# Attention steps of a cross-attention block moved against the feed-forward groups of a slot

## Chip, cores and metric

One core of a Trainium2 chip. The metric is device time in microseconds, from start to end of one execution.

## What is computed

One transformer block with cross-attention in float32, for 8 batches of 1024 rows of width 512 and a context of 64 rows per batch (16 heads of 32, feed-forward width 2048):

```python
q = _layer_norm(query, ln1_g, ln1_b)
qh = (q @ wq + bq).reshape(Bq, Sq, H, hd)
kh = (context @ wk + bk).reshape(Bq, Sc, H, hd)
vh = (context @ wv + bv).reshape(Bq, Sc, H, hd)
scores = jnp.where(allowed, jnp.einsum('bqhd,bkhd->bhqk', qh, kh) * scale, NEG_INF)
o = jnp.einsum('bhqk,bkhd->bqhd', jax.nn.softmax(scores), vh).reshape(Bq, Sq, Dm)
x = query + o @ wo + bo
h = _layer_norm(x, ln2_g, ln2_b)
return x + jax.nn.gelu(h @ w1 + b1, approximate=False) @ w2 + b2
```

## The kernel before

**Numbers in pairs.** Every float32 operand of a matmul is split into two float16 parts, "high" and "low", and a product is the sum of three matmuls: high by high, high by low, low by high. So each tile on its way to TensorE needs two steps: ScalarE writes the high part (a copy with a scale), then VectorE writes the low part, the difference (the helper `low`, L959 and L960, a scalar_tensor_tensor).

**Chunks and slots.** The 8192 rows are cut into 16 chunks of 512. Slot c computes the attention of chunk c and, interleaved with it, the feed-forward of chunk c - 1. Slot 0 has attention alone, slot 16 has feed-forward alone. `slots` (L424) calls each engine's `slot` in the same order, with slots 2 to 13 in a hardware loop of two slots a turn; even slots begin a new batch and mask their first tile. Each engine runs its own instruction stream strictly in the order written; semaphores join them.

**Feed-forward in groups.** A slot has 19 groups, each with two positions, or steps (2g and 2g + 1), 38 in all. In group g below 16 TensorE computes the hidden tile of unit g (L1557, 24 matmuls of 256 columns). ScalarE applies GELU to it (L881), GpSimd forms three sums or differences of its parts, the factors (L630 to L632), ScalarE writes their high part (L889, in group g + 1) and VectorE their low part (L960, `low(g)` below, in group g + 1), and in group g + 3 TensorE does the product (L1579, 21 matmuls of 256 columns: seven products of a scheme that saves one in eight). GELU of unit g + 2 waits for low(g), since there are two factor buffers; hidden group g + 2 waits for GELU g, since there are two banks. Units 0 to 7 belong to the first 256 rows of the chunk and units 8 to 15 to the second; both accumulate in the same four banks (`ff2_ps`). So after product 7 VectorE must drain the banks (`drain(0)`, six instructions at L1256, at the start of group 11) before product 8 may open them again, in the order bank 0, 1, 2, 3 (L1577), and after product 15 `drain(1)` follows at the end of VectorE's slot; the next slot's product 0 waits for it.

**Attention in steps.** What an engine does for the attention in a slot, and when, stands in `PLAN` (L59), a table from position to steps (kind, tile). TensorE runs group g as: hidden group g, steps of position 2g, product g - 3, steps of position 2g + 1. VectorE: drain(0) if due, steps of 2g, low(g - 1), steps of 2g + 1. ScalarE: GELU g, high part of unit g - 1, steps of 2g and 2g + 1. GpSimd: steps of 2g, sums of unit g, steps of 2g + 1. The kinds:

- Q: queries. TensorE multiplies by wq (L1301, 12 matmuls of 512 columns a step); the third step waits for ScalarE's copy of the first (L814), since there are two banks; VectorE splits the result (L1184, L1186).
- S, E, U, M, Z, L: scores (L1458), the exponential (L822), row sums and reciprocal (L1223, L1226), the multiplication on GpSimd (L617), high part of the probabilities (L831) and low part (L960 into `qT`). Behind L the DMA queue of SyncE moves each tile transposed (L504), and V waits for all four moves.
- V: values by probabilities (L1498), copied by ScalarE (L834) and VectorE. O: outputs (L1301 with wo), followed on VectorE by the residual (L1238) and the statistics of the second norm; R: its reciprocal root on GpSimd (L585); G and D: that norm applied (L949), its high part on ScalarE (L808) and its low part on VectorE (L956), then moved transposed by SyncE for the hidden groups of the next slot.
- N, r, A, C: the same for the first norm of the next chunk: statistics, root, applied and high part (A, L949 and L808), low part (C, L956). SyncE then moves it transposed into `act_T`, where Q of the next slot reads it. `norm_hl` has two buffers, so the high part of A2 waits until the tile of C0 has been moved, and that of A3 until C1's has (L805).
- b, B: biases added by GpSimd (L612, L622) early in the slot.

Slot 0 has a plan of its own. Slot 1 has `PLAN_SECOND` at its start and `PLAN_LATE` for the rest, which shifts the steps of PLAN with `later_in_second` (L93), because slot 1 also converts the weights w1 and w2: `conversions_at` (L381) gives the pieces of w1, four of which (0 to 3) are converted in slot 0 by `CONV_AT` and twelve in slot 1 by `W1_AT`; hidden group 4 of slot 1 waits for pieces 8 to 11.

Of the kernel before, what the change touches and what calls it, by code (L numbers as in the profile page):

```python
# [17 lines left out]
D = 512  # L18
KT = D // P
# [32 lines left out]
GROUPS = NJ + LAG  # L52
# [40 lines left out]
def later_in_second(position):  # L93
    return position if position < 7 else position + 4 if position < 23 else min(position + 6, 2 * GROUPS - 1)
# [16 lines left out]
W1_AT = {0: (4, 5), 1: (6, 7), 5: (8, 9), 6: (10, 11), 10: (12, 13), 11: (14, 15)}  # L111
# [9 lines left out]
CONV_AT = {16: (0, 1), 18: (2, 3)}  # L121
# [11 lines left out]
def cross_attention_block(nc, x, context, wq, wk, wv, bq, bk, bv, wo, bo,  # L133
# [5 lines left out]
    with ExitStack() as ctx:  # L139
# [3 lines left out]
        def sem(name):  # L143
            return ctx.enter_context(nc.semaphore(name))
# [186 lines left out]
        kv_ps = sem("kv_ps")  # L331
# [45 lines left out]
        conv_w1 = {}  # L377
# [3 lines left out]
        def conversions_at(c, position):  # L381

            n = CONV_AT.get(position, ()) if isinstance(c, int) and c == 0 else (
                W1_AT.get(position, ()) if isinstance(c, int) and c == 1 else ())
            return [CONV_Q + k for k in n]
# [323 lines left out]
        def _(act):  # L709
            def convert(n):  # L710

                src, scale, hi, lo = conversions[n]
                for piece in range(N1 // 2, N1):
                    if n == conv_w1[piece] - KT:
                        act.wait_ge(w2_lo_set, 8 * (piece - 1))
                nc.scalar.activation(hi, src, ACT.Copy, scale=scale).then_inc(conv_hi, 1)
# [141 lines left out]
            for n in range(CONV_K, CONV_Q):  # L858
                convert(n)
# [8 lines left out]
            def slot(c, par, attn, ff, batch, after=None):  # L868
                first = isinstance(c, int) and c == 0
                for g in range(GROUPS):  # L870
# [20 lines left out]
                    for position in (2 * g, 2 * g + 1):  # L891
# [5 lines left out]
                        for n in conversions_at(c, position):  # L897
                            convert(n)
# [12 lines left out]
        def _(dve):  # L911
# [233 lines left out]
            def aside(c, position):  # L1145
# [12 lines left out]
                for n in conversions_at(c, position):  # L1158
                    convert(n)
# [453 lines left out]
```

## Time and profile before

| | us |
|---|---|
| median of 3 runs | 2041.74 (2041.68 to 2043.87) |
| the profiled execution | 2039.22 |
| its span, first to last instruction | 2037.4 |
| TensorE busy, matmuls | 1805.2 |
| VectorE busy | 1405.4 |
| GpSimd busy | 1125.7 |
| ScalarE busy | 950.0 |
| mean granted TensorE clock | 0.948 of full |

The span and the times in the rows further down come from the one profiled execution, which lies 2.5 us under the median. A row of a timeline gives the start from the span's start, the length, the engine, the line of the kernel, the operation with output and inputs, the count, and in brackets how long the engine was idle before it and what released it. A matmul's end is modelled, so groups of matmuls overlap by a little: 24 matmuls of a hidden group are listed with 2.78 us and the next work starts 2.62 us after they do. A product of 21 is listed with 2.46 and takes 2.29.

### The profile page before, as it was taken

The numbers are of one execution on the slowest core, as the hardware profiler recorded it, in microseconds if no ns is written. First come the engines' busy times: TensorE is split into PE (matmuls) and PEld (weight loads), VectorE is DVE, ScalarE is ACT, GpSimd is POOL, SyncE is SP. The second block draws the span as 40 slices with busy tenths as digits, with TensorE's granted clock in tenths as the row PEclk, the third lists the DMA queues.
The fourth block names the chain that finished last, engine by engine and source line by source line (L and its number), as shares of the span: only waits on it lengthen the run. The fifth ranks groups of instructions, "written<-read, shape, count | busy, mean of one in ns | idle before, by whom it ended". The sixth has DMA issues, their size and how long they took to land.

```text
span 2037.4 us, 39392 instructions
## 1 busy us (share of the span) xinstructions
PE 1805.2 (89%) x15634; PEld 1366.5 (67%) x15634; DVE 1405.4 (69%) x1807; ACT 950.0 (47%) x1331; POOL 1125.7 (55%) x1149
## 2 busy tenths in 40 slices
PE   6657789899889999899998999899898999989998
PEld 3335657676667767666776766777676677757687
DVE  6887767667666766767677666777767676776734
ACT  6745525353453635435363543636344363634442
POOL 2666646365556636455563655556355654645563
PEclk9878889999999999999999999999899999999999
DMA  8520232313223230322413032231403223130310
GB/s 307 117 55 1 42 91 42 73 25 73 49 47 78 43 81 13 78 47 42 92 37 78 12 78 56 43 83 32 79 24 73 53 43 91 22 76 29 53 32 21
DMA packets 297842, 122.97 MB, mean 60 GB/s; under 512 B 271496, under 2 KB 271536, under 8 KB 297520
## 3 DMA queue, kind: packets, MB, share of 16 engines
q1 hardware_dynamic: 297648, 120.38, 26.4%
q8 instruction: 122, 2.00, 0.4%
q14 instruction: 72, 0.59, 0.1%
HBM read 36.07 MB, written 18.87 MB: 27 GB/s over the span
## 4 chain that ended last, share of the span: by engine, by line
POOL 38%; issue 34%; PE 14%; DVE 9%; ACT 2%; DMA 1%; DVEq 1%; SPq 1%; POOLq 0%; ACTq 0%
POOL arena L630 8%; POOL arena L631 8%; POOL arena L632 8%; PE ff_ps L1557 6%; PE ff_ps L1579 4%; POOL rstd L585 3%; POOL arena L617 3%; POOL x_sb L612 3%; PE at_ps L1301 3%; POOL arena L622 3%; DVE w_all L960 2%; DVE arena L960 1%; DVE arena L1256 1%; ACT arena L889 1%; DVE arena L1200 1%
## 5 line engine op out<-in xcount | busy, mean ns | idle before, releaser
L1579 PE MATMUL ff_ps<-w_all,arena 128*128 128x256 f16 x5376 | 682.1, 286 | 128.4 <-DVE arena L1256 65.2
L1557 PE MATMUL ff_ps<-arena,w_all 128*128 128x256 f16 x6144 | 715.7, 275 | 36.4 <-DVE w_all L960 26.2
L1579 PEld LDWEIGHTS ff_ps<-w_all,arena 128*128 128x128 f16 x5376 | 537.9, 102 | 242.8 <-issue 86.7
L1557 PEld LDWEIGHTS ff_ps<-arena,w_all 128*128 128x128 f16 x6144 | 604.8, 99 | 127.9 <-DVE w_all L960 27.3
L960 DVE SCALAR_TENSOR_TENSOR arena<-arena,scales 128x896 f16<-128x896 f32 x256 | 361.8, 1413 | 278.6 <-ACT arena L889 277.5
L630 POOL TENSOR_TENSOR arena<-arena 128x256 f32<-128x256 f32 x256 | 240.3, 939 | 538.5 <-ACT arena L881 538.5
L881 ACT ACTIVATE arena<-ff_ps,b1p,scales 128x256 f32<-128x256 f32 x512 | 260.7, 559 | 470.4 <-PE ff_ps L1557 320.9
L889 ACT ACTIVATE arena<-arena,scales 128x896 f16<-128x896 f32 x256 | 265.5, 1037 | 86.0 <-POOL arena L632 86.0
L585 POOL TENSOR_TENSOR rstd<-ve,minus_half 128x1 f32<-128x1 f32 x128 | 99.6, 778 | 265.6 <-DVE ve L932 265.5
L631 POOL TENSOR_TENSOR arena<-arena 128x256 f32<-128x256 f32 x256 | 237.4, 927 | 0.0
L808 ACT ACTIVATE norm_hl<-xhat 128x512 f16<-128x512 f32 x120 | 75.3, 629 | 320.5 <-DVE xhat L949 280.0
L632 POOL TENSOR_TENSOR arena<-arena 128x128 f32<-128x128 f32 x256 | 217.0, 848 | 0.0
L1256 DVE SCALAR_TENSOR_TENSOR arena<-ff_ps,scales,arena 128x512 f32<-128x512 f32 x192 | 143.9, 750 | 48.0 <-PE ff_ps L1579 42.3
L1301 PE MATMUL at_ps<-wo_hi,act_T 128*128 128x512 f16 x512 | 155.4, 379 | 13.4 <-DVE act_T L960 13.4
L1301 PE MATMUL at_ps<-act_T,wq_hi 128*128 128x512 f16 x496 | 147.7, 379 | 13.5 <-ACT arena L814 13.5
L617 POOL TENSOR_TENSOR arena<-arena,row_stats 128x1024 f32<-128x1024 f32 x64 | 121.9, 1915 | 43.1 <-DVE row_stats L1226 43.1
L956 DVE TENSOR_TENSOR norm_hl<-xhat,norm_hl 128x512 f16<-128x512 f32 x120 | 100.3, 845 | 27.1 <-ACT norm_hl L808 27.1
L1198 DVE TENSOR_REDUCE row_stats<-at_ps 128x16 f32<-128x1024 f32 x54 | 65.1, 1206 | 59.0 <-PE at_ps L1458 59.0
L960 DVE SCALAR_TENSOR_TENSOR qT<-arena,qT 128x1024 f16<-128x1024 f32 x62 | 104.3, 1720 | 1.7 <-ACT qT L831 1.7
L960 DVE SCALAR_TENSOR_TENSOR act_T<-at_ps,act_T 128x512 f16<-128x512 f32 x66 | 42.6, 686 | 85.7 <-ACT act_T L834 83.7
L1301 PEld LDWEIGHTS at_ps<-wo_hi,act_T 128*128 128x128 f16 x512 | 50.1, 98 | 76.5 <-DVE act_T L960 18.1
L1301 PE MATMUL at_ps<-wo_lo,act_T 128*128 128x512 f16 x256 | 97.0, 379 | 0.0
(171 smaller groups left out, 1675.7 us busy)
## 6 DMA issues: line engine op xcount, KB each, us to landing
x_sb<-in_x SPq DMA_DIRECT2D x64, 256.0 KB, 2.7
out_x<-arena SPq DMA_DIRECT2D x64, 256.0 KB, 2.2
w_all<-in_L_xattn_w SPq DMA_DIRECT2D x6, 1024.0 KB, 10.6
arena<-in_L_xattn_w SPq DMA_DIRECT2D x4, 1024.0 KB, 11.6
arena<-v_d SPq DMA_DIRECT2D x14, 128.0 KB, 2.7
arena<-in_ctx SPq DMA_DIRECT2D x1, 1024.0 KB, 5.5
arena<-in_L_xattn_wk SPq DMA_DIRECT2D x1, 1024.0 KB, 8.1
arena<-in_L_xattn_wq SPq DMA_DIRECT2D x1, 1024.0 KB, 7.5
```

What stands on the lines that cost most here:

```text
L585: nc.gpsimd.tensor_tensor(rstd[:, n:n + 1], ve[:, n:n + 1], minus_half[:, :], ALU.pow).then_inc(ln_rstd, 1)
L617: nc.gpsimd.tensor_tensor(pr, pr, rsum[:, t, :].unsqueeze(2).to_broadcast([P, HEADS, SC]), ALU.mult).then_inc(p_norm, 1)
L630: nc.gpsimd.tensor_tensor(f[:, 3:5], f[:, 0:2], f[:, 7:9], ALU.add).then_inc(g_sum, 1)
L631: nc.gpsimd.tensor_tensor(f[:, 5:7], f[:, 0:9:8], f[:, 1:8:6], ALU.subtract).then_inc(g_sum, 1)
L632: nc.gpsimd.tensor_tensor(f[:, 2], f[:, 1], f[:, 7], ALU.add).then_inc(g_sum, 1)
L881: last = nc.scalar.activation(factors[g % 2][:, at:at + HALF], ff1_ps[:, g % 2, odd * HALF:(odd + 1) * HALF], ACT.Gelu, bias=b1p[:, j:j + ...
L889: nc.scalar.activation(g_pair[u % NG][:, 0], factors[u % 2][:, FACTORS], ACT.Copy, scale=col(SG)).then_inc(g_hi, 1)
L960: nc.vector.scalar_tensor_tensor(lo, src, factor, hi, ALU.mult, ALU.subtract).then_inc(done, 1)
L1256: nc.vector.scalar_tensor_tensor(into, products, col(factor), into, ALU.mult, ALU.add).then_inc(out_set, 1)
L1301: last = nc.tensor.matmul(out_ap, s, m, start=(i == 0), stop=(i == n - 1))
L1557: last = nc.tensor.matmul(ff1_ps[:, g % 2, odd * HALF:(odd + 1) * HALF], s[:, k, cut], old[:, m, k, tokens], start=(odd == 0 and k == 0 an ...
L1579: last = nc.tensor.matmul(ff2_ps[:, bank, side * HALF:(side + 1) * HALF], pair[:, s, m * P:(m + 1) * P], w2_units[:, u % NU, m, a], start= ...
```

## The change

The table PLAN gets new positions. Queries go from position 7 to 6, so on TensorE ahead of product 0 in group 3. Z2 and Z3 go from 18 and 19 to 20 and 21, L2 and L3 from 19 to 23, so on VectorE behind drain(0). V goes from 23 and 24 to 27 and 28; the outputs and the second norm from 25 to 28 to 29 to 32. The next chunk's norm, A and C, goes from 29 to 32 to 33 to 36; its statistics N2 and N3 go from 28 to 33. Group 16, positions 32 and 33, is the one with the last high and low parts of factors, so that A and C come after those. `later_in_second` is adjusted: in slot 1 Q stays at 11, V and O stay where they are, Z2 and Z3 move by 2, L2 and L3 from 23 to 25, N2 and N3 from 34 to 35. Four pieces of w1 (4 to 7) get their high parts in slot 0 at position 24 on ScalarE and their low parts at position 0 of slot 1 on VectorE; before, both stood at positions 0 and 1 of slot 1. ScalarE gets one wait for them (`kv_ps`), since they overwrite the context's tiles.

```diff
--- before.py
+++ after.py
@@ -58,18 +58,18 @@
 
 PLAN = {
     0: [("b", 0)], 1: [("b", 1), ("B", 0)], 2: [("b", 2)], 3: [("b", 3), ("B", 1)], 5: [("B", 2)],
-    7: [("Q", 0), ("Q", 1), ("Q", 2), ("Q", 3)],
+    6: [("Q", 0), ("Q", 1), ("Q", 2), ("Q", 3)],
     8: [("S", 0)], 9: [("B", 3)], 10: [("S", 1)], 11: [("E", 0), ("E", 1)], 12: [("S", 2)],
     13: [("U", 0), ("U", 1), ("M", 0)], 14: [("S", 3), ("M", 1)],
     15: [("Z", 0), ("Z", 1), ("L", 0), ("L", 1), ("E", 2), ("E", 3)],
     16: [("U", 2), ("U", 3), ("M", 2)], 17: [("M", 3)],
-    18: [("Z", 2)], 19: [("Z", 3), ("L", 2), ("L", 3)],
-    23: [("V", 0), ("V", 1)], 24: [("V", 2), ("V", 3)],
-    25: [("O", 0), ("R", 0), ("O", 1), ("R", 1), ("G", 0), ("O", 2), ("R", 2), ("G", 1), ("D", 0), ("O", 3),
+    20: [("Z", 2)], 21: [("Z", 3)], 23: [("L", 2), ("L", 3)],
+    27: [("V", 0), ("V", 1)], 28: [("V", 2), ("V", 3)],
+    29: [("O", 0), ("R", 0), ("O", 1), ("R", 1), ("G", 0), ("O", 2), ("R", 2), ("G", 1), ("D", 0), ("O", 3),
          ("R", 3), ("D", 1)],
-    26: [("G", 2)], 27: [("D", 2), ("G", 3), ("N", 0), ("r", 0), ("N", 1), ("r", 1)],
-    28: [("D", 3), ("N", 2), ("r", 2), ("N", 3), ("r", 3)],
-    29: [("A", 0), ("A", 1), ("C", 0)], 30: [("C", 1), ("A", 2)], 31: [("C", 2), ("A", 3)], 32: [("C", 3)],
+    30: [("G", 2)], 31: [("D", 2), ("G", 3), ("N", 0), ("r", 0), ("N", 1), ("r", 1)], 32: [("D", 3)],
+    33: [("N", 2), ("r", 2), ("N", 3), ("r", 3), ("A", 0), ("A", 1), ("C", 0)],
+    34: [("C", 1), ("A", 2)], 35: [("C", 2), ("A", 3)], 36: [("C", 3)],
 }
 
 PLAN_FIRST = {
@@ -91,7 +91,7 @@
 
 
 def later_in_second(position):
-    return position if position < 7 else position + 4 if position < 23 else min(position + 6, 2 * GROUPS - 1)
+    return 11 if position == 6 else position + 4 if position < 23 else min(position + 2, 2 * GROUPS - 1)
 
 
 PLAN_LATE = {}
@@ -108,7 +108,10 @@
 SUMS_AT = {0: (2,), 2: (3,), 9: (4,), 11: (5,), 12: (6,), 13: (7,)}
 
 
-W1_AT = {0: (4, 5), 1: (6, 7), 5: (8, 9), 6: (10, 11), 10: (12, 13), 11: (14, 15)}
+W1_HIGH_AT = ({16: (0, 1), 18: (2, 3), 24: (4, 5, 6, 7)},
+              {5: (8, 9), 6: (10, 11), 10: (12, 13), 11: (14, 15)})
+W1_LOW_AT = ({16: (0, 1), 18: (2, 3)},
+             {0: (4, 5, 6, 7), 5: (8, 9), 6: (10, 11), 10: (12, 13), 11: (14, 15)})
 W2_POOL_AT = {0: 0, 2: 1, 5: 2, 7: 3, 10: 4, 12: 5, 14: 6, 16: 7}
 W2_AT = {2: 0, 4: 1, 7: 2, 9: 3, 12: 4, 14: 5, 16: 6, 18: 7}
 
@@ -118,7 +121,7 @@
 
 REDUCE_PE = {2: (0, 2), 3: (14, 15)}
 REDUCE_DVE = {2: (0, 1), 3: (14, 15)}
-CONV_AT = {16: (0, 1), 18: (2, 3)}
+
 VALUES_AT = 3
 VALUE_SCALES_AT = 1
 
@@ -378,10 +381,9 @@
         for n in range(N1):
             conv_w1[n] = convert_pieces(w1_raw[n], lambda k: gs2[:, k:k + 1], w1_pairs[:, n, 0], w1_pairs[:, n, 1])
 
-        def conversions_at(c, position):
-
-            n = CONV_AT.get(position, ()) if isinstance(c, int) and c == 0 else (
-                W1_AT.get(position, ()) if isinstance(c, int) and c == 1 else ())
+        def conversions_at(c, position, places):
+
+            n = places[c].get(position, ()) if isinstance(c, int) and c < 2 else ()
             return [CONV_Q + k for k in n]
 
         def unit_at(c, position):
@@ -710,6 +712,8 @@
             def convert(n):
 
                 src, scale, hi, lo = conversions[n]
+                if n == conv_w1[1] - KT:
+                    act.wait_ge(kv_ps, 2 * KT)
                 for piece in range(N1 // 2, N1):
                     if n == conv_w1[piece] - KT:
                         act.wait_ge(w2_lo_set, 8 * (piece - 1))
@@ -894,7 +898,7 @@
                                 step(c, par, kind, t)
                         if first and position == SCALES_AT + 1:
                             act.wait_ge(scales_ready[3], 1)
-                        for n in conversions_at(c, position):
+                        for n in conversions_at(c, position, W1_HIGH_AT):
                             convert(n)
                         if unit_at(c, position) is not None:
                             convert_unit(unit_at(c, position))
@@ -1155,7 +1159,7 @@
                     value_scales()
                 if isinstance(c, int) and c == 0 and position == SCALES_AT:
                     feed_forward_scales()
-                for n in conversions_at(c, position):
+                for n in conversions_at(c, position, W1_LOW_AT):
                     convert(n)
                 if unit_at(c, position) is not None:
                     convert_unit(unit_at(c, position))
```

## Rows read from the trace of the kernel before

**Rows 1.** Page, part 1: busy us of each engine (share), instructions.

```profile
PE 1805.2 (89%) x15634; PEld 1366.5 (67%) x15634; DVE 1405.4 (69%) x1807; ACT 950.0 (47%) x1331; POOL 1125.7 (55%) x1149
```

**Rows 2.** Waits: engine, line, releaser; us in all, times, longest.

```profile
PE ff_ps L1579 <- DVE arena L1256: 65.2, 18, 4.7
```

**Rows 3.** Timeline of PE, slot 8: start, us, instructions [idle before, releaser].

```profile
1063.04 2.78 PE L1557 MATMUL ff_ps<-arena,w_all 128*128 128x256 f16 x24
...
1070.50 4.87 PE L1579 MATMUL ff_ps<-w_all,arena 128*128 128x256 f16 x21 [4.68 <-DVE arena L1256]
...
1076.39 2.79 PE L1557 MATMUL ff_ps<-arena,w_all 128*128 128x256 f16 x24
...
1079.12 0.84 PE L1498 MATMUL at_ps<-arena 64*32 64x512 f16 x24
...
1093.41 2.78 PE L1557 MATMUL ff_ps<-arena,w_all 128*128 128x256 f16 x24
...
1112.73 3.91 PE L1579 MATMUL ff_ps<-w_all,arena 128*128 128x256 f16 x21 [2.13 <-DVE arena L960]
...
1120.36 10.64 PE L1557 MATMUL ff_ps<-arena,w_all 128*128 128x256 f16 x96
...
1139.37 0.61 PE L1301 MATMUL at_ps<-act_T,wq_hi 128*128 128x512 f16 x2 [0.89 <-ACT arena L814]
```

**Rows 4.** Timeline of DVE, slot 8, around the drain.

```profile
1061.25 1.70 DVE L960 SCALAR_TENSOR_TENSOR arena<-arena,scales 128x896 f16<-128x896 f32 x1 [2.11 <-ACT arena L889]
...
1062.87 3.41 DVE L960 SCALAR_TENSOR_TENSOR qT<-arena,qT 128x1024 f16<-128x1024 f32 x2
...
1067.70 1.21 DVE L960 SCALAR_TENSOR_TENSOR arena<-arena,scales 128x896 f16<-128x896 f32 x1 [1.42 <-ACT arena L889]
...
1068.83 4.67 DVE L1256 SCALAR_TENSOR_TENSOR arena<-ff_ps,scales,arena 128x512 f32<-128x512 f32 x6
```

**Rows 5.** Timeline of POOL, slot 8: factor sums, units 9 and 11.

```profile
1061.96 1.57 POOL L630 TENSOR_TENSOR arena<-arena 128x256 f32<-128x256 f32 x1
...
1065.16 1.43 POOL L632 TENSOR_TENSOR arena<-arena 128x128 f32<-128x128 f32 x1
...
1070.79 0.73 POOL L631 TENSOR_TENSOR arena<-arena 128x256 f32<-128x256 f32 x1
```

**Rows 6.** Timeline of DVE, slot 16: drain of the first half.

```profile
1997.73 4.67 DVE L1256 SCALAR_TENSOR_TENSOR arena<-ff_ps,scales,arena 128x512 f32<-128x512 f32 x6
```

**Rows 7.** Timeline of PE, slot 16: last products of unit 8.

```profile
2000.88 2.07 PE L1579 MATMUL ff_ps<-w_all,arena 128*128 128x256 f16 x15 [0.67 <-DVE arena L1256]
```

**Rows 8.** Stretches: us, PE, PEld, DVE, ACT, POOL, granted clock, DMA, GB/s.

```profile
994.00:998.00 4.00, 3.23 (x17) 1.99 (x14) 2.88 (x4) 1.71 (x3) 0.78 (x1) 0.57 0.48 71
...
1999.00:2003.00 4.00, 3.16 (x26) 2.02 (x24) 3.86 (x6) 1.95 (x3) 1.83 (x3) 1.00 0.01 4
```

**Rows 9.** DMA issues by line; the last column is us to landing.

```profile
arena<-qT SPq DMA_TRANSPOSE x62, 4.7
```

**Rows 10.** Timeline of DVE, slot 8: A0 and A1.

```profile
1106.81 1.47 DVE L949 TENSOR_SCALAR xhat<-x_sb,mv,rstd 128x512 f32<-128x512 f32 x2
```

**Rows 11.** Timeline of ACT, slots 8 and 9: A3, GELU 0, queries.

```profile
1115.26 0.63 ACT L808 ACTIVATE norm_hl<-xhat 128x512 f16<-128x512 f32 x1 [1.74 <-DVE xhat L949]
...
1123.26 1.02 ACT L881 ACTIVATE arena<-ff_ps,b1p,scales 128x256 f32<-128x256 f32 x2 [6.44 <-PE ff_ps L1557]
...
1138.55 1.43 ACT L814 ACTIVATE arena<-at_ps,bqp,scales 128x512 f32<-128x512 f32 x2
```

**Rows 12.** Timeline of PE, slot 2: hidden groups 2 and 3.

```profile
286.96 7.34 PE L1557 MATMUL ff_ps<-arena,w_all 128*128 128x256 f16 x48 [8.63 <-ACT arena L881]
```

**Rows 13.** Timeline of ACT, slot 2: GELU of groups 0, 1.

```profile
285.90 1.92 ACT L881 ACTIVATE arena<-ff_ps,b1p,scales 128x256 f32<-128x256 f32 x4
```

**Rows 14.** Timeline of ACT, slot 1: four weight conversions.

```profile
115.62 2.55 ACT L716 ACTIVATE w_all<-w_all,gs 128x512 f16<-128x512 f32 x4
```

**Rows 15.** Timeline of PE, slot 1: hidden group 4.

```profile
148.06 4.21 PE L1557 MATMUL ff_ps<-arena,w_all 128*128 128x256 f16 x24 [15.82 <-DVE w_all L960]
```

## The prediction

> **What bounds the kernel now.** The busy shares on the page come first: TensorE (PE) is busy for 89% of the span [rows 1], so what can be won or lost is its idle time and the time in which it runs at half its clock. The waits say who ends that idle time; the feed-forward product is the biggest loser, and the releaser that costs most is the drain of the product banks on VectorE (DVE): 65.2 us [rows 2]. Then one steady slot, read on PE in order of time. I use slot 8 and count times from the span's start.
>
> Two places lose time. **Group 11**: hidden group 11 starts at 1063.04 and, at the pace of 2.62 us for one group (10.64 less 2.78, over three), ends at 1065.66. Product 8 then waits 4.68 us for the drain, runs 4.87 instead of 2.46 us, and hidden group 12 starts at 1076.39: 10.7 us for work of 2.29 + 0.78 (one product, one half of the values, each less its pipeline tail) [rows 3]. 7.6 us are lost. **The tail**: two waits for late factors (2.13 us, then a shorter one) and a product of 3.91 us, and then the next slot's queries, whose third step waits at 1139.37 [rows 3]. So group 11 is bound by DVE's order, the tail by a chain through DVE, ScalarE (ACT) and GpSimd (POOL).
>
> **Part 1, group 11.** The change takes L2 and L3 from step 19 to step 23, behind the drain. Before, low(8) starts at 1061.25, L2 and L3 hold DVE for 3.41 us, low(9) starts only at 1067.70 and the drain at 1068.83 [rows 4]. But low(9) did not wait for L2 and L3 alone: it needs the factor sums of unit 9 on POOL. Those begin at 1061.96 (behind M3, which doesn't move) and end at 1065.16 + 1.43 = 1066.6, 4.6 us for three sums that take 0.73, 0.73 and 0.46 when nothing is beside them (one of them in the rows) [rows 5]. With L2 and L3 gone only the first stays beside low(8): 1.57 + 0.73 + 0.46 = 2.8. So low(9) and the drain come 1.9 us earlier, the drain at 1066.9, still 1.2 us after hidden group 11 has ended. How the product fares behind a drain that is just in time is shown by slot 16: drain at 1997.73, last products out at 2002.8, 5.1 us later, with two short pauses [rows 6, 7]. So product 8 ends at 1072.0 against 1067.95 without a wait: 4.0 us lost, 4.2 with a little of half clock. **Gain 3.4 us a slot**, bounds 2.3 (the product at half clock throughout, half its extra 2.4 us hidden under the drain's pace) and 4.5 (low(8) and its neighbours undisturbed too). In slots 2 to 15: 14 x 3.4 = 48 us.
>
> Here a page and a row disagree. In slot 16, between 1999 and 2003, the product runs in pieces between such pauses, and the granted clock is 1.00 [rows 8]; so I charge almost nothing for clock. The Trainium skill (TensorE: Matmul & The Clock Gate, A second HAM failure mode: psum-queue depth-cycling) says that small idle pieces between groups of matmuls, while PSUM banks are cycled, make the clock oscillate. By that rule product 8 would run at half clock and the gain would be 2.3 us instead of 3.4, some 15 us more time in all, inside the forecast's own spread.
>
> **Part 2, values and outputs two groups down.** V and O keep their neighbours (product, V, hidden, V, product, O), so the short wait ahead of O stays. L2 and L3 follow the drain (4.7 us, 1066.9 to 1071.6) and low(10), and end near 1076; V comes near 1082 (1072 and two hidden groups, two products). The DMA transpose of L3's rows takes 4.7 us to land [rows 9], near 1081: hidden, with 1 us to spare. If that cover is gone it costs up to 2 us a slot.
>
> **Part 3, the next norm behind the last factor.** Let T be the end of the last hidden group that follows the outputs: group 13 before (1093.41 + 2.62 = 1096.0), group 15 after. DVE, ACT and POOL do the same work behind T in both kernels up to A0: D, G, N and one low step; N2, N3 and the low step only change places. A0 starts at 1106.81, T + 10.8 [rows 10], and A3's copy on ACT ends at 1115.26 + 0.63, T + 19.9; A2 and A3 wait there for a DMA transpose to free their buffer [rows 11]. Before, that is harmless: ACT's next GELU, of the next slot's group 0, comes at 1123.26, when PE has just finished it. After, PE has only four products and four hidden groups ahead: low(15) ends near T + 8.8 (A0 less about 2 us for N2 and N3), one product and two hidden groups later, near T + 16.4, it wants hidden group 2, and that needs GELU 0, which stands in ACT's queue **behind A3**. So GELU 0 starts at T + 19.9. Queued behind it are both sums on POOL and the low steps on DVE. The trace has this case already: in slot 1 the norm stands at steps 35 to 37, GELU 0 of slot 2 starts at 285.90, and PE sat idle 8.63 us for it and then took 7.34 us for two hidden groups [rows 12, 13].
>
> **Part 4, queries one step up.** From GELU 0 to the first query step on ACT POOL's queue decides: sums, b1, B0, b2, sums, b3, B1, sums. 1123.26 to 1138.55 is 15.3 us [rows 11], and the third query matmul starts 0.8 us later, at GELU 0 + 16.1 [rows 3]. Moving Q ahead of product 0 takes 2.29 us of PE work out of that interval and shortens nothing else, so by itself it turns 2.3 us of work into a wait; product 0 later waits for nothing, since the drain (4.7 us behind C3) ends near T + 25.
>
> Tail sum: T to the third query step is 19.9 + 16.1 = 36.0 us after. Before it is 1139.37 - 1096.0 = 43.3, less the three products and two hidden groups that now lie outside (3 x 2.29 + 2 x 2.62 = 12.1): 31.2. **Loss 4.8 us**, bounds 4.2 and 5.3 (A0 to A3 half a microsecond either way). Then clock: PE idles about 2.7 us before that query step. In the tail of before an idle of 2.13 us was followed by a product 1.45 us too long [rows 3], with a granted clock of 0.57 between 994 and 998 in slot 7 [rows 8]. I add 1.4; bounds 0 and 3 (two 4.87-like products). **6.2 us at each of 13 boundaries** (2-3 to 14-15): 81 us.
>
> **Rest.** Boundary 1-2: only Q moves, 2.3 + 1.4 = 3.7. Boundary 15-16 has no next norm; outputs two groups later leave the last low step behind G3 and D3: about 1, bounds 0 and 2.1. Slot 1: four weight conversions leave its start; on ACT they took 2.55 us [rows 14], and hidden group 4 waits 15.82 us on the chain behind them [rows 15]: I take -2.5, bounds 0 and -5. In slot 0 they fall into ACT's free time behind H3. SP issues the same DMAs in the same order; its key loads are done before C0 as now.
>
> Sum: -48 + 81 + 4 + 1 - 2.5 = **+35 us**. The profiled execution took 2039.2 us (span 2037.4), the median is 2041.7: 2075.
>
> **Rivals.** (a) *The clock holds through the new idle.* 13 x 4.8 - 14 x 3.6 + 2.3 + 1 - 2.5 = +13, about 2053; slower all the same, or with the other terms at their good ends level. For it: 0.9 us waits inside Q never cost clock; against: the tail's 2.13 us, which did. Chance 0.21. (b) *Faster: the norm's way to A3.* It decides from one point: if A3's copy ends before T + 18.5, the boundary costs less than the 3.4 us of group 11 when the clock holds. Low(14) and b0 no longer stand among A2 and A3, and might have kept them. If it ends at T + 17, the boundary costs 1.9 and the slot wins 1.5: -20 us, near 2021. Against: A2's copy waits for the transpose of C0, which nothing here shortens, and slot 1, with neither in the way, had the 8.63 us wait all the same [rows 12]. Chance 0.17. (c) *The values come too early for their transposes*, 2 us more in 14 slots: 2103. For it: 1 us to spare; against: PE is late at that point by its own waits. Chance 0.12. (d) *The drain isn't first in effect*, because unit 9's sums stay slow beside other DVE work: gain 1.5 instead of 3.4, 2101. Chance 0.05. The forecast keeps 0.45.
>
> **Numbers.** 2075 is the forecast's. Its own spread is 2055 to 2095. The range reaches to (a) and halfway to (b) below and to (c) above: 2030 to 2108. 0.2% is 4 us, about what this measurement can tell from nothing: faster 0.17 (b), within 0.06 (out of (a)), slower 0.77.
>
> **What would show it.** In the profile after: the wait of product 8 for the drain shorter, 1 to 2.6 us instead of 4.7; a new row, hidden group 2 waiting for ACT's GELU by 2 to 5 us in every slot; the wait of the third query matmul for ACT grown from 0.9 to 2.5 to 5 us; the two waits for low(14) and low(15) down to one. If hidden group 2 waits for nothing, part 3 is wrong; if the span is under 2037 us, the sum is.

## The result, and the profile after

The changed kernel takes **2070.49 us** (median of 3, 2063.29 to 2079.92) against 2041.74 before: ratio 1.0141, 95% interval 1.0075 to 1.0207. It is slower, by 28.8 us at the medians; the forecast was 2075. Its profiled execution has a span of 2068.4 us, 31.0 more than before.

TensorE's line of the page, first part, after (busy us, share, instructions):

```profile
PE 1788.0 (86%) x15634; PEld 1358.5 (66%) x15634; DVE 1369.5 (66%) x1807; ACT 950.5 (46%) x1331; POOL 1084.1 (52%) x1149
```

Against [rows 1] TensorE is busy for 17.2 us less with the same instructions: more of them ran at the full clock (mean granted clock 0.956, before 0.948). DVE and POOL are less busy too. And still the span grew: there are 48 us more in which TensorE does nothing. The waits of PE, after, say where (us in all, times, longest):

```profile
PE ff_ps L1561 <- ACT arena L885: 76.6, 14, 8.6
PE ff_ps L1583 <- DVE arena L1260: 45.4, 31, 2.7
PE at_ps L1305 <- ACT arena L818: 40.7, 16, 3.2
PE ff_ps L1583 <- DVE arena L964: 29.0, 15, 5.0
```

Lines have moved by 4: L1561 is the hidden group, L1583 the product, L1305 queries and outputs, L1260 the drain, L885 GELU, L893 and L964 the high and low parts, L818 the copy of the queries. The wait for the drain was 65.2 us in 18 pieces [rows 2], and is 45.4 in 31 short ones, of 2.7 at most where it was 4.7. The fourth row, products that wait for a low part, was 51.1. On top now stands a row that hardly existed: hidden groups waiting for GELU, 76.6 us in 14 pieces (before: one, of 8.63 [rows 12]). The third row, queries that wait for ScalarE's copy, was 13.5 us. So 42 us less are waited at the products and 95 more at the GELUs and the queries. The new wait isn't the old one moved on: in experiment 2, where the wait for the drain is back, it is 74.6 us all the same.

**Group 11.** PE in slot 8, after:

```profile
1078.35 2.78 PE L1561 MATMUL ff_ps<-arena,w_all 128*128 128x256 f16 x24
1083.85 0.82 PE L1583 MATMUL ff_ps<-w_all,arena 128*128 128x256 f16 x6 [2.71 <-DVE arena L1260]
1085.33 2.08 PE L1583 MATMUL ff_ps<-w_all,arena 128*128 128x256 f16 x15 [0.67 <-DVE arena L1260]
1087.24 2.78 PE L1561 MATMUL ff_ps<-arena,w_all 128*128 128x256 f16 x24
```

Between the end of hidden group 11 (1080.97) and the start of group 12 lie 6.27 us for 2.29 of work: 4.0 lost, the forecast's number. The same pattern as [rows 7], in two pieces with pauses, at a granted clock of 1.00 (stretch of the product: us, then PE, PEld, DVE, ACT and POOL busy, clock, DMA share, GB/s):

```profile
1083.80:1087.20 3.40, 2.69 (x21) 1.80 (x22) 3.29 (x5) 0.94 (x2) 1.83 (x3) 1.00 0.02 7
```

VectorE beside it, from low(9) on:

```profile
1081.04 1.21 DVE L964 SCALAR_TENSOR_TENSOR arena<-arena,scales 128x896 f16<-128x896 f32 x1 [2.79 <-ACT arena L893]
1082.18 4.67 DVE L1260 SCALAR_TENSOR_TENSOR arena<-ff_ps,scales,arena 128x512 f32<-128x512 f32 x6
1086.76 1.15 DVE L964 SCALAR_TENSOR_TENSOR arena<-arena,scales 128x896 f16<-128x896 f32 x1
1087.82 2.35 DVE L964 SCALAR_TENSOR_TENSOR qT<-arena,qT 128x1024 f16<-128x1024 f32 x2
```

The drain starts 1.2 us behind the end of hidden group 11, as worked out. L2 and L3 come last, and take 2.35 us where they took 3.41 [rows 4]. What let low(9) come earlier are the factor sums of unit 9 on POOL:

```profile
1077.27 1.57 POOL L632 TENSOR_TENSOR arena<-arena 128x256 f32<-128x256 f32 x1
1078.80 0.72 POOL L633 TENSOR_TENSOR arena<-arena 128x256 f32<-128x256 f32 x1
1079.48 0.45 POOL L634 TENSOR_TENSOR arena<-arena 128x128 f32<-128x128 f32 x1
```

The first stands beside low(8) and is slow, the other two are alone: 2.7 us against 4.6 [rows 5].

**The tail.** PE from the last hidden group of slot 8 (T is its end, 1117.57) to the queries of slot 9; most matmuls that waited for nothing are left out:

```profile
1114.95 2.78 PE L1561 MATMUL ff_ps<-arena,w_all 128*128 128x256 f16 x24
...
1126.37 2.47 PE L1583 MATMUL ff_ps<-w_all,arena 128*128 128x256 f16 x21 [1.75 <-DVE arena L964]
1128.67 5.40 PE L1561 MATMUL ff_ps<-arena,w_all 128*128 128x256 f16 x48
1138.01 6.72 PE L1561 MATMUL ff_ps<-arena,w_all 128*128 128x256 f16 x48 [3.93 <-ACT arena L885]
...
1153.13 0.60 PE L1305 MATMUL at_ps<-act_T,wq_hi 128*128 128x512 f16 x2 [3.23 <-ACT arena L818]
...
1155.77 1.06 PE L1305 MATMUL at_ps<-act_T,wq_hi 128*128 128x512 f16 x2
```

ScalarE over the same boundary:

```profile
1134.44 0.63 ACT L812 ACTIVATE norm_hl<-xhat 128x512 f16<-128x512 f32 x1 [4.35 <-DMA act_T<-norm_hl]
1136.41 0.63 ACT L812 ACTIVATE norm_hl<-xhat 128x512 f16<-128x512 f32 x1 [1.34 <-DMA act_T<-norm_hl]
1136.95 1.92 ACT L885 ACTIVATE arena<-ff_ps,b1p,scales 128x256 f32<-128x256 f32 x4
```

This is the mechanism of the forecast, piece by piece: A2 and A3 wait for the DMA that frees their buffer, GELU 0 stands behind A3 and starts at T + 19.4 (forecast 19.9), the two GELUs are already queued (four pieces in one row), PE sits idle 3.93 us, and the third query step comes at T + 35.56 (forecast 36.0). Behind the idle time the clock falls: the two hidden groups take 6.72 us instead of 5.4, and at this boundary pairs of query matmuls take 1.06 instead of 0.59, at a granted clock of 0.76 (columns as above):

```profile
1153.00:1160.00 7.00, 6.87 (x24) 2.79 (x25) 3.94 (x6) 1.52 (x3) 1.99 (x3) 0.76 0.00 1
```

At most boundaries the queries do not slow down. The same stretch one slot earlier, from the third query step of slot 8 on, which had waited 2.83 us:

```profile
1032.95:1039.95 7.00, 7.00 (x41) 3.99 (x42) 4.67 (x8) 2.17 (x3) 1.85 (x3) 1.00 0.00 0
```

**Not foreseen.** In the tail of slot 9, GELU 0 waits again, on ScalarE:

```profile
1258.91 0.63 ACT L812 ACTIVATE norm_hl<-xhat 128x512 f16<-128x512 f32 x1 [1.22 <-DVE xhat L953]
1262.10 1.93 ACT L885 ACTIVATE arena<-ff_ps,b1p,scales 128x256 f32<-128x256 f32 x4 [2.56 <-issue]
```

A3 is done at T + 19.8 (T = 1239.73), and nothing that the profile shows holds GELU 0 back, yet it starts 2.6 us later; hidden group 2 then waits 6.94 us. The 14 waits of hidden group 2 alternate: 3.8 to 5.1 at most boundaries, 6.9 to 7.3 at five of them, 8.56 at the first. The five are where the hardware loop over slots 2 to 13 turns. Experiment 3 tests that.

### The profile page after: what moved, and what is told of

It reads as the page before. It is cut to its first block, busy times and chain, and to the rows that moved or that the text cites. A ratio compares the mean times of both kernels' runs of the same rounds, so it can differ in the third digit from the quotient of the medians.

```text
span 2068.4 us, 39392 instructions
## 1 busy us (share of the span) xinstructions
PE 1788.0 (86%) x15634; PEld 1358.5 (66%) x15634; DVE 1369.5 (66%) x1807; ACT 950.5 (46%) x1331; POOL 1084.1 (52%) x1149
## 4 chain that ended last, share of the span: by engine, by line
POOL 28%; PE 25%; issue 24%; DVE 14%; ACT 4%; DMA 2%; DVEq 2%; SPq 0%; POOLq 0%; ACTq 0%
PE ff_ps L1561 9%; PE at_ps L1305 7%; PE ff_ps L1583 7%; POOL arena L632 6%; POOL arena L633 6%; POOL arena L634 4%; POOL x_sb L614 4%; POOL arena L624 3%; POOL arena L619 3%; DVE arena L1260 3%; ACT arena L893 2%; DVE w_all L964 2%; DVEq L932 1%; DVE arena L964 1%; DVE stats L931 1%
## 5 line engine op out<-in xcount | busy, mean ns | idle before, releaser
L1561 PE MATMUL ff_ps<-arena,w_all 128*128 128x256 f16 x6144 | 737.6, 280 | 98.4 <-ACT arena L885 76.6
L1561 PEld LDWEIGHTS ff_ps<-arena,w_all 128*128 128x128 f16 x6144 | 614.1, 100 | 197.1 <-ACT arena L885 80.5
L1583 PE MATMUL ff_ps<-w_all,arena 128*128 128x256 f16 x5376 | 644.2, 277 | 86.2 <-DVE arena L1260 45.4
L1583 PEld LDWEIGHTS ff_ps<-w_all,arena 128*128 128x128 f16 x5376 | 520.8, 99 | 184.9 <-issue 58.4
L964 DVE SCALAR_TENSOR_TENSOR arena<-arena,scales 128x896 f16<-128x896 f32 x256 | 356.8, 1394 | 292.4 <-ACT arena L893 292.4
L632 POOL TENSOR_TENSOR arena<-arena 128x256 f32<-128x256 f32 x256 | 227.6, 889 | 597.8 <-ACT arena L885 597.8
L885 ACT ACTIVATE arena<-ff_ps,b1p,scales 128x256 f32<-128x256 f32 x512 | 259.4, 560 | 541.1 <-PE ff_ps L1561 367.3
L893 ACT ACTIVATE arena<-arena,scales 128x896 f16<-128x896 f32 x256 | 265.8, 1038 | 69.6 <-POOL arena L634 69.6
L633 POOL TENSOR_TENSOR arena<-arena 128x256 f32<-128x256 f32 x256 | 217.4, 849 | 0.0
L634 POOL TENSOR_TENSOR arena<-arena 128x128 f32<-128x128 f32 x256 | 211.2, 825 | 0.0
L1305 PE MATMUL at_ps<-act_T,wq_hi 128*128 128x512 f16 x496 | 151.3, 387 | 40.7 <-ACT arena L818 40.7
L1305 PE MATMUL at_ps<-wo_hi,act_T 128*128 128x512 f16 x512 | 155.4, 379 | 13.4 <-DVE act_T L964 13.4
L1260 DVE SCALAR_TENSOR_TENSOR arena<-ff_ps,scales,arena 128x512 f32<-128x512 f32 x192 | 143.9, 749 | 11.4 <-PE ff_ps L1583 5.7
L1305 PEld LDWEIGHTS at_ps<-act_T,wq_hi 128*128 128x128 f16 x496 | 47.8, 99 | 102.0 <-ACT arena L818 48.5
L1202 DVE TENSOR_REDUCE row_stats<-at_ps 128x16 f32<-128x1024 f32 x54 | 65.2, 1206 | 66.7 <-PE at_ps L1462 66.7
L1305 PEld LDWEIGHTS at_ps<-wo_hi,act_T 128*128 128x128 f16 x512 | 50.0, 98 | 76.6 <-DVE act_T L964 18.1
L1188 DVE CAST qT<-arena 128x512 f16<-128x512 f32 x64 | 32.1, 501 | 99.3 <-ACT arena L818 99.2
L1305 PE MATMUL at_ps<-wo_lo,act_T 128*128 128x512 f16 x256 | 97.0, 379 | 0.0
```

Of the source, the lines that this page charges most:

```text
L632: nc.gpsimd.tensor_tensor(f[:, 3:5], f[:, 0:2], f[:, 7:9], ALU.add).then_inc(g_sum, 1)
L633: nc.gpsimd.tensor_tensor(f[:, 5:7], f[:, 0:9:8], f[:, 1:8:6], ALU.subtract).then_inc(g_sum, 1)
L634: nc.gpsimd.tensor_tensor(f[:, 2], f[:, 1], f[:, 7], ALU.add).then_inc(g_sum, 1)
L885: last = nc.scalar.activation(factors[g % 2][:, at:at + HALF], ff1_ps[:, g % 2, odd * HALF:(odd + 1) * HALF], ACT.Gelu, bias=b1p[:, j:j + ...
L893: nc.scalar.activation(g_pair[u % NG][:, 0], factors[u % 2][:, FACTORS], ACT.Copy, scale=col(SG)).then_inc(g_hi, 1)
L964: nc.vector.scalar_tensor_tensor(lo, src, factor, hi, ALU.mult, ALU.subtract).then_inc(done, 1)
```

## The experiments

Each edit is against the changed kernel, and none leaves work out. Ratios are to the kernel before, measured on the same chip in the same job.

**1. Queries back behind product 0.**

```diff
-    6: [("Q", 0), ("Q", 1), ("Q", 2), ("Q", 3)],
+    7: [("Q", 0), ("Q", 1), ("Q", 2), ("Q", 3)],
...
-    return 11 if position == 6 else position + 4 if position < 23 else min(position + 2, 2 * GROUPS - 1)
+    return 11 if position == 7 else position + 4 if position < 23 else min(position + 2, 2 * GROUPS - 1)
```

> The changed kernel with Q alone back at position 7, behind product 0. My theory (from GELU 0 to the first query copy POOL's queue sets the time, so a product less in that interval is a wait more): the wait of the third query step for ScalarE falls from 2.9 to about 0.6 us, hidden group 2 still waits 4 and 7 us for GELU 0, and 14 slots win 2.3 us each: near 2038 us. Rival (the queries were moved because product 0 would come too early for the second drain): product 0 waits instead for the drain or for low(0), 2 us or more in each slot, and the time stays near 2070.

Measured: 2043.53 us (10 runs), ratio 0.9996, interval 0.9984 to 1.0009; the span of the profiled run is 2043.4. So this one position carries 25 us of the spans, 27 of the medians, and without it the rest of the change is worth nothing either way. (The changed kernel has three runs only, so its ratio, and each difference taken from it, is good to about 13 us.) PE at the boundary from slot 8 to 9 in this kernel:

```profile
1131.01 5.41 PE L1561 MATMUL ff_ps<-arena,w_all 128*128 128x256 f16 x48 [3.65 <-ACT arena L885]
1137.56 2.46 PE L1583 MATMUL ff_ps<-w_all,arena 128*128 128x256 f16 x21 [1.14 <-DVE arena L964]
1146.15 0.60 PE L1305 MATMUL at_ps<-act_T,wq_hi 128*128 128x512 f16 x2 [0.94 <-ACT arena L818]
```

The wait for GELU 0 is still there. Product 0 now fills part of the time in which POOL works toward the queries: the third query step waits 0.94 us instead of 3.23, and about 0.5 at most other boundaries. Product 0 itself waits at this boundary alone. That is the 2.3 us of part 4. The interval from the start of GELU 0 to the third query step shows it directly: it is 16.1 or 16.2 us in the kernel before and in the changed one, in every slot from 2 to 15, and here 16.1 to 16.2 in all but slot 4 (16.45). Taking 2.29 us of TensorE's work out of an interval whose length doesn't depend on it turns that work into a wait.

**2. Lows ahead of the drain again**, queries as changed.

```diff
-    20: [("Z", 2)], 21: [("Z", 3)], 23: [("L", 2), ("L", 3)],
+    18: [("Z", 2)], 19: [("Z", 3), ("L", 2), ("L", 3)],
```

> The changed kernel with Z2, Z3, L2 and L3 back at positions 18 and 19, ahead of the first drain; everything else as changed. My theory: product 8 waits 4.1 to 4.7 us for the drain again instead of 2.1 to 2.7, and runs at half clock behind it; 3.5 to 4 us more in each of 14 slots, near 2122 us. Rival (the sums of unit 9 or the GELU chain set the drain's start, not L2 and L3): the wait grows by less than 1 us and the time by less than 15.

Measured: 2102.09 us (4 runs), ratio 1.0293 (1.0275 to 1.0310), span 2098.8. PE in group 11 of slot 8:

```profile
1098.62 4.64 PE L1583 MATMUL ff_ps<-w_all,arena 128*128 128x256 f16 x21 [4.66 <-DVE arena L1260]
1103.09 2.78 PE L1561 MATMUL ff_ps<-arena,w_all 128*128 128x256 f16 x24
```

The old wait and the half clock are back, as in [rows 3]. The price, 30.4 us by the spans, 2.2 a slot, is less than expected. Group 11 alone loses 2.7 us more a slot, some 37 in 14 slots; part of the rest is that the queries, whose third step waits 2.3 to 3.0 us here, run at the full clock in all 14 slots.

**3. The loop's turn moved**: slot 2 written out, slots 3 to 14 in the loop. The order of the work within the slots is the same.

```diff
+            slot(2, 0, True, True, 1, None)
             with eng.Fori(0, BATCH - 2) as i:
-                slot(2 * i + 2, 0, True, True, i + 1, None)
                 slot(2 * i + 3, 1, True, True, None, i + 2)
-            slot(NCHUNK - 2, 0, True, True, BATCH - 1, None)
+                slot(2 * i + 4, 0, True, True, i + 2, None)
```

> The changed kernel with the hardware loop over slots 3 to 14 (odd, even) in place of 2 to 13 (even, odd); the same work in the same order. In the changed kernel hidden group 2 waits 7 us for GELU 0 in slots 4, 6, 8, 10 and 12 and 3.9 us in the odd slots. Theory A (ScalarE is held about 3 us where the loop turns, between A3 and GELU 0): the 7 us waits move to slots 5, 7, 9, 11 and 13, the even slots have 3.9 to 4.5, and the time stays within 5 us. Theory B (the key and value loads that SyncE issues in odd slots ahead of the transposes make A3 late): the 7 us waits stay in the even slots.

Measured: 2077.6 us, ratio 1.0179 (1.0160 to 1.0199), span 2072.6: 7 us above the changed kernel at the medians and 4 by the spans, where at most 5 was expected; the two intervals overlap. The waits of hidden group 2, at the boundaries 8 to 9 and 9 to 10:

```profile
1140.01 7.37 PE L1561 MATMUL ff_ps<-arena,w_all 128*128 128x256 f16 x48 [6.46 <-ACT arena L885]
1260.74 6.75 PE L1561 MATMUL ff_ps<-arena,w_all 128*128 128x256 f16 x48 [4.45 <-ACT arena L885]
```

The long one has changed places with the short one (3.93 and 6.94 in the changed kernel). All five long waits moved on by one slot with the turn of the loop, so it is the turn and not what odd slots do (theory B had the long waits stay). The waits of ScalarE list it in both kernels, with the same size; here as the changed kernel has it:

```profile
ACT arena L885 <- issue: 12.8, 5, 2.6
```

**4. Weight pieces 4 to 7 converted in slot 1 again.**

```diff
-W1_HIGH_AT = ({16: (0, 1), 18: (2, 3), 24: (4, 5, 6, 7)},
-              {5: (8, 9), 6: (10, 11), 10: (12, 13), 11: (14, 15)})
-W1_LOW_AT = ({16: (0, 1), 18: (2, 3)},
-             {0: (4, 5, 6, 7), 5: (8, 9), 6: (10, 11), 10: (12, 13), 11: (14, 15)})
+W1_HIGH_AT = ({16: (0, 1), 18: (2, 3)},
+              {0: (4, 5), 1: (6, 7), 5: (8, 9), 6: (10, 11), 10: (12, 13), 11: (14, 15)})
+W1_LOW_AT = W1_HIGH_AT
```

> The changed kernel with the four pieces of w1 back at the start of slot 1. My theory: outputs of slot 1 start about 3 us later (252.5 before, near 255.6 then) and nothing else changes: near 2073 us. Rival (the move of these pieces is hidden by the chain through w2): no change in slot 1, and the 3 us came from the later Z and L steps.

Measured: 2075.17 us, ratio 1.0153 (1.0132 to 1.0174). The interval overlaps that of the changed kernel, so the total doesn't tell the two apart. The place does. First the start of the outputs of slot 1 in this kernel, then in the changed one:

```profile
256.44 0.39 PE L1304 MATMUL at_ps<-wo_hi,act_T 128*128 128x512 f16 x1 [0.68 <-DVE act_T L963]
```

```profile
252.51 0.39 PE L1305 MATMUL at_ps<-wo_hi,act_T 128*128 128x512 f16 x1 [0.69 <-DVE act_T L964]
```

These 3.9 us alone prove little, because slot 1 doesn't begin at the same time in every execution: its first hidden group starts at 109.9 to 113.8 in the ten kernels, and in experiment 1, whose slot 1 is that of the changed kernel, the outputs begin at 257.6. The stretch from that hidden group to the first output is the better measure: 145.5 us here and 145.2 in the kernel before, 142.2 in the changed kernel, and 141.8 to 143.8 in the seven other kernels with the four pieces moved. So the move brings some 3 us in slot 1. The rival, that the later Z and L steps brought them, fails: they are later here too, and in experiments 2 and 7 they are early and the stretch is 141.8 us.

**5. The norm split at the boundary.** If A2 and A3 are in ScalarE's queue ahead of GELU 0 only because they stand in the table there, they can go behind it. VectorE still applies the norm to tiles 2 and 3 at position 34; their high parts on ScalarE and low parts on VectorE open the next slot. (In the tables x is VectorE's part of A; y, ScalarE's part, and c, which is C, stand in the slot that reads them.)

```diff
-    34: [("C", 1), ("A", 2)], 35: [("C", 2), ("A", 3)], 36: [("C", 3)],
+    34: [("C", 1), ("x", 2), ("x", 3)],
...
+PLAN_OPENING = {0: [("y", 2), ("y", 3), ("c", 2), ("c", 3)]}
...
-            return PLAN.get(position, [])
+            return PLAN_OPENING.get(position, []) + PLAN.get(position, [])
...
-                elif kind in "GAa":
+                elif kind in "GAay":
...
-                    elif kind == "A" and not last:
+                    elif kind in "Ax" and not last:
```

> The changed kernel with the end of the next norm split: VectorE applies A2 and A3 (steps 34) in the slot, but their high parts on ScalarE and C2, C3 on VectorE come at position 0 of the next slot, behind GELU 0 and behind the second drain. The same instructions, in another order. My theory (GELU 0 behind A3 is what costs): hidden group 2 waits for nothing, the loop's turn is hidden again, the queries now wait up to 2 us for their last transpose; from the last hidden group to the third query step about 31 us instead of 35.6 and 38.5: near 1995 us. Rival (the tail is bound by the drain and the low steps on VectorE whatever ScalarE does): GELU 2 and low(0) come no earlier, under 15 us are won.

Measured: 2023.51 us, ratio 0.9915 (0.9897 to 0.9933), span 2017.8. Faster than both kernels, and 28 us short of what was expected. The waits of PE:

```profile
PE at_ps L1307 <- DMA act_T<-norm_hl: 47.9, 14, 5.1
PE ff_ps L1585 <- DVE arena L1262: 43.8, 30, 2.7
PE ff_ps L1585 <- DVE arena L966: 28.8, 15, 4.9
PE ff_ps L1563 <- ACT arena L887: 20.3, 15, 4.3
```

The wait for GELU went from 76.6 to 20.3 us, which confirms part 3: GELU 0 now starts at T + 13.9 to 15.5 from slot 3 on. But C2 and C3 now follow drain(1) on VectorE, and with the queries one step up they are wanted before their transposes have landed: 47.9 us in 14 pieces, a row that is new. The third query step comes at T + 31.2 to 33.0 into slots whose boundary holds no turn of the loop, where 31 was expected, and at T + 34.5 to 35.1 behind a turn.

**6. The same, with the queries back at position 7** (the edits of 5 and 1 together).

> As the kernel with the split norm, and Q back at position 7. My theory: product 0 covers the wait of the queries for their transposes and for the first query copy; 2.3 us less in 14 slots than with Q at 6: near 1965 us, faster than both kernels. Rival: product 0 waits for low(0), which now stands behind C2 and C3 and the drain on VectorE, and nothing is won over the queries at 6.

Measured: **1977.59 us** (1975.25 to 1977.72), ratio **0.9684** (0.9666 to 0.9703), span 1975.0, mean granted clock 0.970: 64 us faster than the kernel before, and 13 us short of what was expected. PE at the boundary from slot 8 to 9:

```profile
1080.01 2.47 PE L1585 MATMUL ff_ps<-w_all,arena 128*128 128x256 f16 x21 [1.75 <-DVE arena L966]
1082.31 8.02 PE L1563 MATMUL ff_ps<-arena,w_all 128*128 128x256 f16 x72
1091.35 2.79 PE L1563 MATMUL ff_ps<-arena,w_all 128*128 128x256 f16 x24 [1.01 <-ACT arena L887]
1095.10 2.47 PE L1585 MATMUL ff_ps<-w_all,arena 128*128 128x256 f16 x21 [0.95 <-DVE arena L966]
```

Hidden groups 0, 1 and 2 run in one piece (x72), group 3 and product 0 wait a microsecond each, and the queries behind them run without a pause at the full clock. The gain of part 1 is kept here, and the norm no longer takes it back: of the 62 us by the spans, 43 are in group 11 (4.2 us lost a slot, before 7.24), 18 at the boundaries from 2-3 to 14-15 and 4 at boundary 1-2. The rival named the cost that is left: product 0 waits for low(0), which stands behind the drain, C2 and C3. Its row, waits for low parts, grew from the 28.8 us of experiment 5 to 48.9; product 0 waits longest, 2.3 to 3.6 us, in slots 4, 8, 10 and 12, each behind a turn of the loop.

**7. Lows ahead of the drain and queries back**, the fourth corner of experiments 1 and 2 (both edits together).

> The changed kernel with both of its parts undone that were tried singly before: queries after product 0 again, and Z2, Z3, L2, L3 ahead of the drain again. What is left of the change is the later values, outputs and norm (A3 behind the last factor) and the weight conversions. Theory (the terms add): 2043 with the queries back alone, and the lows ahead of the drain cost 2.2 us a slot as they did in the changed kernel, so 2043 + 31 = 2074 us, and the later norm by itself costs some 33 us, 2.4 a slot. Rival (half of part 1's worth was hidden in the changed kernel by a clock that was lost anyway; with the queries back it counts in full, 3.4 us a slot): 2043 + 48 = 2091 us.

Measured: 2068.56 us, ratio 1.0121 (1.0104 to 1.0138), span 2066.1. The theory that the terms add expected 2074, the rival 2091: the terms add, to within 5 us. The four corners, as ratios to before:

| | queries at 7 | queries at 6 |
|---|---|---|
| lows behind the drain | 0.9996 | 1.0141 |
| lows ahead of the drain | 1.0121 | 1.0293 |

The queries cost 0.0145 and 0.0172 (30 and 35 us), the lows bring 0.0125 and 0.0152 (26 and 31 us), and what is left of the change costs 0.0121 (25 us; 33 were expected). That this is chiefly the later norm is argued, from the wait for GELU of 76.3 us in this kernel; the norm was not moved alone. The two values of each pair differ by 0.0027, less than the interval of the changed kernel.

**8. Low(0) ahead of C3**, on top of experiment 6.

```diff
-PLAN_OPENING = {0: [("y", 2), ("y", 3), ("c", 2), ("c", 3)]}
+PLAN_OPENING = {0: [("y", 2), ("y", 3), ("c", 2)], 3: [("c", 3)]}
```

> The split norm with the queries back, and in it C3 moved from the start of the next slot to behind low(0). Theory (low(0) is what product 0 waits for, 0.95 us in even slots and 2.42 in odd ones, and C3 holds it up by 0.95): each boundary saves 0.95 us, 14 x 0.95 = 13, so 1964 us. Rival (C3's rows then come late by their DMA transpose, and the queries wait for them instead): 1978 or more, with a row of PE waiting for the DMA transpose in the queries.

Measured: 1992.32 us, ratio 0.9748 (0.9726 to 0.9771): slower than experiment 6 by 15 us. The rival was right. The waits of PE show the exchange (in experiment 6 the second row was 48.9 us and the third 2.2):

```profile
PE ff_ps L1585 <- DVE arena L1262: 43.4, 29, 2.7
PE ff_ps L1585 <- DVE arena L966: 36.8, 20, 4.9
PE at_ps L1307 <- DMA act_T<-norm_hl: 21.3, 11, 2.5
```

12 us saved at product 0 and 19 spent on the transpose of C3's rows.

## Why the prediction was right, and where its terms were off

The time was forecast 4.5 us too high at the median, and the mechanisms of the two large terms were the ones named. That the number came out so close is luck: one term was taken four times too large, and a cost that was not foreseen filled its place. The terms, measured on the profiled runs:

| term | forecast | measured | how |
|---|---|---|---|
| part 1, group 11 | -48 | -44 | 7.24 us lost there before, 4.08 after, 14 slots |
| boundaries 2-3 to 14-15, without clock | +62 | +67 | from outputs to third query step; 13 of it are turns of the loop |
| clock at these boundaries | +18 | +5 | queries longer in three slots, by 1.4, 1.7 and 1.6 us |
| boundary 1-2 | +3.7 | +2.2 | outputs of slot 1 to third query step of slot 2 |
| boundary 15-16 | +1 | +1.1 | end behind the outputs of slot 15 |
| slot 1 | -2.5 | -3.1 | outputs of slot 1 start at 252.51, before at 255.63 |
| values, and clock behind product 8 | 0 | +3 | groups 12 and 13, and the first half of the values |

(Lost in group 11: from the end of hidden group 11 to the start of 12, less 2.29 for the product and, before, 0.78 for the values. For the +67, the five blocks that moved across are taken out: before, from the first output to the third query step, 13 boundaries take 737.6 us; after, 647.5, and 13 x 12.1 of work now lies outside. The sum of the measured terms is +31, the difference of the spans.)

**Part 1** held in its working: drain 1.2 us behind hidden group 11, 4.0 us lost in slot 8. The loss, 4.08 us on average, varies from slot to slot, with the wait (2.1 or 2.7 us) and with the clock: 3.4 to 4.0 us in nine slots, where the product runs at the full clock, and 4.3 to 5.3 in five, where it falls. One of these, from slot 10:

```profile
1329.11 4.86 PE L1583 MATMUL ff_ps<-w_all,arena 128*128 128x256 f16 x21 [2.73 <-DVE arena L1260]
```

The forecast weighed a rule against this: the Trainium skill (TensorE: Matmul & The Clock Gate, A second HAM failure mode: psum-queue depth-cycling) has the clock oscillate where short idle pieces stand between matmuls that cycle PSUM banks. In nine of the 14 slots the granted clock of the product is 1.00, in the other five it is 0.50 to 0.71; the row [rows 8] was the better guide, and the gain was 3.2, not 2.3. Undone by itself, part 1 was worth less than that, 23 to 30 us by the spans (experiments 1 and 7, after and 2). The wait returns in full (4.66) but the half clock behind it is shorter: the loss in group 11 is then 6.5 to 6.8 us and not 7.24. Why the clock fares better there I did not settle.

**Part 2** cost nothing, as forecast, and its margin was as thin as said: the last transpose landed 0.1 to 3.3 us ahead of the values, with a median of 1.3, and the values waited 0.16 us in slot 5 and 0.39 in slot 1, nowhere else. Rival (c) was a microsecond away.

**Part 3** was the step that decides, and it was right: GELU 0 behind A3, GELU 0 at T + 19.4. Rival (b) needed A3's copy done before T + 18.5; it ends at T + 19.5 in the tail of slot 8, and at T + 19.4 to 20.6 in the tails of slots 2 to 14. Experiments 5 and 6 confirm it by taking A3 out of GELU 0's way.

**Part 4** was right in its mechanism: 2.3 us of work turned into a wait, 25 us by the spans, and 33 by experiment 2 against 7. Its clock term was not. The forecast charged 1.4 us for the clock at every boundary, 18 at the 13. Behind the wait in the queries (1.7 to 3.2 us) the clock fell only in slots 5, 9 and 11, and in the other 11 the queries took no longer than before: 4.6 us in all, a third of a microsecond a slot. In slot 9, shown above, it fell; in slot 8 it held. So rival (a), the clock holding through the new idle time, held in 11 slots of 14. The step that misled was to take the 2.13 us wait of the tail, behind which the product ran slow [rows 3], as the pattern for the queries; the 2.1 us waits for the drain in the changed kernel have the full clock behind them in six slots of seven.

**What was missed**: the turn of the loop on ScalarE, 12.8 us in all. It hid in the forecast's total because the clock was taken too large (18.2 us where 4.6 were measured), and because the boundary without the turn costs 54 us (67 less 13) where 62 were forecast; in slot 8, 0.4 of these 0.6 us a boundary lie ahead of the end of A3. Without the turn the changed kernel would stand near 2058 (an estimate: 2070.5 less 12.8), nearer to the 2053 of rival (a) than to the forecast. The prediction's "2 to 5 us in every slot" for the new wait was therefore wrong at six boundaries of 14, where it was 6.9 to 8.6.

## What to carry to other kernels

When a step is moved later, look first at the in-order queue of an engine that is *not* the bound: a copy that waits for a DMA (A3 here) is harmless while the work behind it isn't wanted yet, and sets the pace of the slot once it is. Price the move by the time from a fixed event to the first work queued behind the moved step, before and after; that gave 4.8 us a boundary and decided the sign. And a local gain may be real while the change as a whole loses: bring the parts back one by one, for here a different place for the last two tiles of the norm and one position for the queries turned 29 us lost into 64 won.

## What the runs showed of the hardware

- **The turn of a hardware loop** costs ScalarE about 2.6 us (12.8 us in five turns, `<- issue`), and moves with the loop (experiment 3). What the time goes into, no run shows. Before the change it cost nothing, because GELU 0 waited 6.4 us or more for TensorE at every boundary from 2-3 on [rows 11] and the turn lay inside that. ScalarE isn't the only engine that it can hold: in experiment 6 VectorE loses 11.6 us to it in five pieces. At the boundary from slot 9 to 10 it stops between drain(1) and C2:

```profile
1199.48 4.67 DVE L1262 SCALAR_TENSOR_TENSOR arena<-ff_ps,scales,arena 128x512 f32<-128x512 f32 x6
1206.50 1.89 DVE L962 TENSOR_TENSOR norm_hl<-xhat,norm_hl 128x512 f16<-128x512 f32 x2 [2.35 <-issue]
```

- **VectorE and GpSimd side by side**: POOL's sum takes 0.72 us alone and 1.57 beside low(8), DVE's two low steps 2.35 us in their new place and 3.41 in the old. The change took 36 us of busy time off VectorE and 42 off GpSimd with the same instruction counts. That it is what stands beside what is read from such rows, and no experiment tests it.
- **The clock after an idle time** isn't the same every time. After waits of 1.7 to 3.2 us in the queries it fell in three slots of 14 (waits of 2.87, 3.23 and 2.87) and held in the rest (up to 3.12), with the same work around it; in experiment 2, with waits of 2.3 to 3.0, it held in all 14. Behind the waits for the drain, 2.1 or 2.7 us, it fell in five products of 14. An average per slot is the most that could be forecast from one trace, and the average itself differs between traces.
